# Attention over 16 batches: the next batch's layer norm moved into the projections, a second staging buffer, and TensorE's program written out

### What does this kernel compute?

```python
x = x + attn(layernorm(x), Wq, Wk, Wv, memory, memory_norm, memory_weight)
x = x + xattn(layernorm(x), k, skip, ctx, ctx, 8)     # causal convolution with k
x = x + ffn(layernorm(x), weight, weight_scale, bias)

def attn(x, ...):                  # 4 query sets, 8 heads of 32, 512 rows a batch
    q, k, v = x @ Wq.T, x @ Wk.T, x @ Wv.T
    a_dot = softmax(q_h @ k_h.T / sqrt(32)) @ v_h
    s = elu(q)
    a_mem = s @ memory / (s @ memory_norm)
    w = sigmoid(memory_weight)
    return a_dot * (1 - w) + a_mem * w
```

### What was edited?

Statistics of the next batch go to stages q1 and q2 of the current one, normalisation to q4 and q5, and the four splits to the four tiles of group 6, in turn through two buffers: the old one and the memory of rq, which is free by then. The transposes count on one semaphore per buffer. The filter's splitting in batch 0 goes from GpSimd to VectorE. TensorE's loops over batches and over the tiles of the linear layer are written out; the other engines keep theirs.

```diff
-XN_AT = {(5, 2): 0, (6, 0): 1, (6, 2): 2, (7, 0): 3}
+XN_AT = {(6, 0): 0, (6, 1): 1, (6, 2): 2, (6, 3): 3}
+BN_AT = {"q1": (0, 1), "q2": (2, 3)}
+NORM_AT = {"q4": (0, 1), "q5": (2, 3)}
...
+        halves_of = [xs[:, :, :], rq[:, :, :].bitcast(F16)]
...
     # SyncE
                     if g == 7 and has_next:
                         sp.wait_ge(pr_filled, (b + 1) * 12)
-                        turn(b + 1, xs, 0)
-                        turn(b + 1, xs, 1)
+                        turn(b + 1, halves_of[0], 0)
                     sp.wait_ge(freed, b * FILLS + AT["rows", g])
                     sp.dma_start(qs[3 * DH:3 * DH + 1, 4 * g:4 * g + 4, :], mrow[:, g % 2, :]).then_inc(ms_in[g % 2], 16)
                     if g == 7 and has_next:
-                        turn(b + 1, xs, 2)
-                        turn(b + 1, xs, 3)
+                        for st in range(1, NS):
+                            turn(b + 1, halves_of[st % 2], st)
...
     # GpSimd: the four filter operations leave batch 0
+                    if t == 2 and has_next:
+                        norm_scale(b + 1)
...
-                    if g == 3 and has_next:
-                        norm_scale(b + 1)
...
     # TensorE
-            loop_first_last(pe, nb, 1, batch)
+            for b in range(nb):
+                batch(b, b > 0, b + 1 < nb)
...
     # ScalarE
                         if has_next and (g, t) in XN_AT:
-                            xn_hi(b + 1, xs, XN_AT[g, t])
+                            st = XN_AT[g, t]
+                            act.wait_ge(xT_in[st % 2], 16 * (NS * (b + 1) + 2 * (st // 2)))
+                            if st == 1:
+                                act.wait_ge(sq_done, 8 * (b + 1))
+                            xn_hi(b + 1, halves_of[st % 2], st)
...
     # VectorE, at the end of each projection stage
+                    if has_next:
+                        for st in BN_AT.get(stage, ()):
+                            bn(b + 1, st)
+                        for st in NORM_AT.get(stage, ()):
+                            normalise(b + 1, st)
...
     # VectorE, in the groups
-                        if has_next and g == 3:
-                            bn(b + 1, t)
-                        if has_next and g == 4:
-                            normalise(b + 1, t)
...
     # TensorE in the linear layer
-            quad_loop(pe, nt, tile)
+            for n in range(nt):
+                tile(n, n // 4, n % 4)
```

More of the change, by code:

```diff
@@ L180, in attention_phase @@
         xn_lo_done = sem("a_xn_lo_done")
-        xT_in = sem("a_xT_in")
+        xT_in = [sem(f"a_xT_in{i}") for i in range(2)]
         mem_in = sem("a_mem_in")
         k_in = sem("a_k_in")
+        k_zero = sem("a_k_zero")
         k_step = sem("a_k_step")
@@ L252, in turn @@
                     sp.wait_ge((xn_hi_done, xn_lo_done)[part], n * NS + st + 1)
-                    sp.dma_start_transpose(half[:, :, st * P:(st + 1) * P], halves[:, part, :]).then_inc(xT_in, 16)
+                    sp.dma_start_transpose(half[:, :, st * P:(st + 1) * P], halves[:, part, :]).then_inc(xT_in[st % 2], 16)
             load_rows(0)
@@ L258, in _ @@
             sp.dma_start(kf[:, P:P + D], k).then_inc(k_in, 16)
-            for n in range(len(CHUNKS)):
-                sp.dma_start(w_raw(n), W_rows[:, :, w_columns(n)]).then_inc(w_in[n], 16)
             for c in range(2):
@@ L263, in _ @@
                 sp.dma_start(mem[:, c, DKV:DKV + 1], memory_norm[c * P:(c + 1) * P, :]).then_inc(mem_in, 16)
+            for n in range(len(CHUNKS)):
+                sp.dma_start(w_raw(n), W_rows[:, :, w_columns(n)]).then_inc(w_in[n], 16)
             for st in range(NS):
                 turn(0, first_halves(st), st)
[L266 to L269, removed]
             def store(b, mixes):
@@ L285, in batch @@
                 for n in range(5):
+                    if n == 3 and not has_prev:
+                        for part, half in enumerate((k_hi, k_lo)):
+                            sp.wait_ge(k_step, 2 + part)
+                            sp.dma_start(k_pad[:, part, :], half).then_inc(k_out, 16)
+                        sp.wait_ge(k_out, 32)
                     if n == 1:
@@ L326, in _ @@
             pool.wait_ge(ready, 3)
+            nc.gpsimd.memset(kf[:, 0:P], 0.0).then_inc(k_zero, 1)
             def norm_scale(n):
@@ L333, in _ @@
             norm_scale(0)
[L334 to L343, removed]
             def add_mixed(g, banks):
@@ L407, in batch @@
                 scored = {}
-                pe.wait_ge(xT_in, 32 * NS * (b + 1))
+                for i in range(2):
+                    pe.wait_ge(xT_in[i], 16 * NS * (b + 1))
                 def score_max(g, chunk, c):
@@ L568, in xn_hi @@
                 act.wait_ge(norm_done, n * NS + st + 1)
-                if halves is xs:
-                    act.wait_ge(xT_in, 32 * (n * NS + st))
                 nc.scalar.activation(halves[:, 0, :], xin[:, st, :], ACT.Copy, scale=XN_S).then_inc(xn_hi_done, 1)
@@ L767, in batch @@
                                                 1.0 / (XN_S * W_S), mixw[:, 4:5], ALU.mult, ALU.mult).then_inc(pr_freed, 1)
+                    if has_next:
[3 more added lines that the diff above has]
+                            normalise(b + 1, st)
+                    if stage == "k0" and not has_prev:
+                        dve.wait_ge(k_zero, 1)
+                        dve.wait_ge(k_in, 16)
+                        nc.vector.tensor_tensor(kf[:, P + D:K_W], kf[:, P:K_W - D], kf[:, 3 * P:K_W - D + 2 * P], ALU.add).then_inc(k_step, 1)
+                        dve.wait_ge(k_step, 1)
+                        nc.vector.tensor_scalar(k_hi, kf, T_S, None, ALU.mult).then_inc(k_step, 1)
+                    if stage == "k1" and not has_prev:
+                        dve.wait_ge(k_step, 2)
+                        nc.vector.scalar_tensor_tensor(out=k_lo, in0=kf, scalar=T_S, in1=k_hi, op0=ALU.mult, op1=ALU.subtract).then_inc(k_step, 1)
                     if stage == "k0" and has_prev:
@@ L779, in batch @@
                             mem_mix(3, t)
-                        if has_next and g == 3:
-                            bn(b + 1, t)
-                        if has_next and g == 4:
-                            normalise(b + 1, t)
                         if has_next and (g, t) in XN_AT:
-                            xn_lo(b + 1, xs, XN_AT[g, t])
+                            st = XN_AT[g, t]
+                            xn_lo(b + 1, halves_of[st % 2], st)
                         if t == SUM_AT and g > 0:
```

### What does the profiler show before the change?

How to read it: one execution, slowest core, us unless ns; L and a number is a source line. 1 busy time by engine, 2 the same in 40 slices (tenths; PEclk the granted TensorE clock), 3 DMA queues, 4 the chain that set the end, 5 groups by cost and what they waited for, 6 DMA issues and landing times. The chain is left out here.

```text
span 6901.9 us, 102676 instructions
## 1 busy us (share of the span) xinstructions
PE 6608.0 (96%) x34052; PEld 2972.8 (43%) x34052; DVE 5296.5 (77%) x6953; ACT 2864.0 (41%) x3697; POOL 3554.7 (52%) x1887
## 2 busy tenths in 40 slices
PE   7999999999999999999979999999999999999899
PEld 3433444334443344334434444444444444444344
DVE  6667655676566765667669999999999999999787
ACT  3344333443334433344344444444444444444211
POOL 3455344544345443454456676666676666666100
PEclk9999999999999999999989999999999999999999
DMA  4221122212222122211222222222222222222577
GB/s 115 72 61 34 52 73 70 61 26 63 73 69 62 25 64 73 68 47 39 65 71 83 82 78 80 72 82 83 82 78 79 74 82 83 83 78 75 138 185 174
DMA packets 416882, 527.23 MB, mean 76 GB/s; under 512 B 232240, under 2 KB 333104, under 8 KB 416368
## 3 DMA queue, kind: packets, MB, share of 16 engines
q1 hardware_dynamic: 416368, 520.36, 26.2%
HBM read 305.30 MB, written 147.29 MB: 66 GB/s over the span
## 5 line engine op out<-in xcount | busy, mean ns | idle before, releaser
L377 POOL TENSOR_TENSOR a_base<-a_base,a_probs 128x1024 f32<-128x1024 f32 x512 | 1233.4, 2439 | 735.0 <-ACT a_probs L624 735.0
L1017 POOL TENSOR_TENSOR c_z<-c_z 128x1024 f32<-128x1024 f32 (+1 forms) x512 | 1094.5, 2138 | 846.8 <-DVE c_z L1292 826.6
L701 DVE TENSOR_REDUCE a_max<-a_ps 128x1 f32<-128x512 f32 x2048 | 1322.6, 684 | 187.5 <-PE a_ps L418 185.4
L1080 PE MATMUL c_y<-c_u_hi,c_toe 128*128 128x512 f16 x3584 | 1359.5, 379 | 8.0 <-DVE c_z L1292 4.7
L1081 PE MATMUL c_y<-c_u_lo,c_toe 128*128 128x512 f16 x3584 | 1359.2, 379 | 0.0
L1082 PE MATMUL c_y<-c_u_hi,c_toe 128*128 128x512 f16 x3584 | 1359.1, 379 | 0.0
L624 ACT ACTIVATE a_probs<-a_score 128x1024 f32<-128x1024 f32 x768 | 783.1, 1024 | 466.0 <-PE a_score L500 427.5
L418 PE MATMUL a_ps<-a_ks,a_qs 96*128 96x512 f16 x2048 | 727.8, 387 | 105.4 <-DVE a_max L701 102.1
L1292 DVE TENSOR_TENSOR c_z<-c_y,c_cT 128x512 f32<-128x512 f32 x1024 | 678.5, 682 | 177.3 <-PE c_y L1082 173.0
L1171 ACT ACTIVATE c_u_hi<-c_u 128x1024 f16<-128x1024 f32 x512 | 539.9, 1054 | 593.0 <-DVE c_u L1266 583.5
L1284 DVE TENSOR_TENSOR c_u_lo<-c_u,c_u_hi 128x1024 f16<-128x1024 f32 x512 | 763.9, 1501 | 3.0 <-ACT c_u_hi L1171 3.0
(11 more groups left out here) (151 smaller groups left out, 10487.3 us busy)
## 6 DMA issues: line engine op xcount, KB each, us to landing
c_toe<-toeplitz_halves SPq DMA_DIRECT2D x64, 704.0 KB, 5.4
a_xin<-in_x SPq DMA_DIRECT2D x64, 512.0 KB, 5.3
a_xres<-in_x SPq DMA_DIRECT2D x16, 2048.0 KB, 8.5
a_qs<-a_qk_hi SPq DMA_DIRECT2D x512, 64.0 KB, 2.0
x_rows<-a_xres SPq DMA_DIRECT2D x16, 2048.0 KB, 8.1
c_xr<-x_rows SPq DMA_DIRECT2D x64, 512.0 KB, 6.9
c_cT<-in_ctx_T SPq DMA_DIRECT2D x64, 512.0 KB, 3.7
c_cr<-in_ctx SPq DMA_DIRECT2D x64, 512.0 KB, 5.2
```

The lines of the kernel that those rows point to most:

```text
L377: nc.gpsimd.tensor_tensor(base[:, g % 2, heads, :], base[:, g % 2, heads, :], block_of(g, t)[:, heads, :], ALU.add).then_inc(added, 1)
L701: nc.vector.reduce_max(maxima[:, g % 2, chunk, c:c + 1], bank[:, :], AX_X).then_inc(freed, 1)
L1017: nc.gpsimd.tensor_tensor(zz[:, :, 0:width], zz[:, :, 0:width], zz[:, :, width:2 * width], ALU.add).then_inc(tree_step, 1)
L1080: nc.tensor.matmul(out[:, :], w_hi, hi[:, cols], start=first, stop=False, skip_group_check=True)
```

### How fast was the old version?

| | |
|---|---|
| time, median of 3 runs | 6896.07 us (6888.12 to 6904.9) |
| profiled execution | 6903.68 us, span 6901.9 us |
| PE busy | 6608.0 us, 96% |
| DVE busy | 5296.5 us, 77% |
| ACT busy | 2864.0 us, 41% |
| POOL busy | 3554.7 us, 52% |
| granted TensorE clock, mean | 0.982 |

### What happened to the run time?

The edit saved 0.53% of the run time.

The changed kernel takes 6863.15 us (median of 5 runs, 6853.59 to 6863.66) against 6896.09 us for the kernel before in the same runs: ratio 0.9947, 95% interval 0.9932 to 0.9961, so 33 us faster by the medians (37 by the ratio) where 176 were forecast. The profiled execution took 6853.59 us (span 6851.8), 50 us less than the profiled one of before; it is the fastest of the five, so differences between the two traces come out larger than that between the medians. Mean granted clock 0.986, against 0.982.

The account below looks back on a forecast made before the run. TensorE was taken to bound the attention phase. From 6896 us: less 184 (groups emptied), less 53 (jumps), plus 68 (new stalls and splits, 4.5 a batch), less 7 (feed-forward loop and start) gave 6720 us, range 6660 to 6785.

Parts of the forecast that it names:

- Groups 3 to 5 become undisturbed: Attention phase: emptying the three groups carrying the next batch's preparation saves 12.3 us in each of 15 batches, 184 us.
- The jump back costs 4.1 us and goes, 13 times: Between TensorE's loop passes: writing its program out removes 2.56 us without instructions plus slow matmuls, 53 us in all.
- Normalisation in q4 and q5 costs 3 us a batch: Next batch's projections: new TensorE stalls, at worst 2 us per stage, likely 3 us for both, slow clock included.
- Four splits in group 6 cost ScalarE 1.5 us a batch: Attention group 6: the four splits moved there load ScalarE and cost perhaps 1.5 us.
- The linear layer and the start give 5 to 10 us: Feed-forward loop and kernel start: the loop and filter work taken from GpSimd may give 5 to 10 us more.
- the jump's slow clock: Behind each jump between loop passes: matmuls of 0.63 us for 0.38, with the idle time some 4.1 us.

### Why was the prediction wrong?

**The main cause.** The change did empty the middle groups, and most of what it saved there came back at two new places, the projections from q4 on and group 6, where the moved work keeps VectorE from freeing the PSUM banks that TensorE waits for. From q4 on TensorE runs side jobs between the projection's matmuls, memory products and maxima, whose banks VectorE has to free. With normalisation and statistics put earlier, in the stages k1 to q2, which have no side jobs, TensorE's waits for those banks fell from 94.2 us to 25.3, and the changed kernel fell from 6863 to 6742 us (ratio to the kernel before 0.9770 instead of 0.9947). With GpSimd's sums beside the splits in group 6 cut to 8 of 512 columns, a kernel that leaves out part of the work, it fell to 6791 us (0.9844), with both to 6690 us (0.9695). By that these two losses cost some 174 us; I had forecast 68.

Step by step, from the groups of batch 6 and the projections of batch 7 in the two traces. This batch gained more than the average: its 218.69 us became 212.30, 6.4 us less, where the 15 batches with a successor gained 60.9 us in the attention phase, 4.1 each.

- *Groups 3 to 5 become undisturbed, 12.3 us a batch.* Right: 57.78 to 44.81 us, 13.0 us, at full clock.
- *The jump back costs 4.1 us and goes, 13 times.* Right for the kernel as it was: from the end of a batch's last sums until VectorE takes up the next batch's first projection 10.35 us became 6.13, and the written-out loops alone gave 40 us (ratio 0.9942), against 53 forecast. Wrong as a term of the sum: beside the moved work the writing-out takes the ratio only from 0.9960 to 0.9947, some 9 us and within the intervals, or 21 us in the traces of the attention phase. The 2.5 us of idle time are saved in either case. The slow clock that I had put to the jump is not: with the work moved and the loops kept, TensorE ran at full clock behind ten of the 13 jumps, and writing the loops out beside the moved work raised its busy time by 9.4 us (3024.78 to 3034.18) for the same matmuls, so slow stretches turned up elsewhere. The Trainium skill says in "Runtime: NRT & Kernel Launch", section "Instruction fetch mechanics", that a taken branch breaks the sequential prefetch of instructions, and names this as one reason why kernels prefer full unrolling. The trace agrees as far as it goes: the 2.56 us without instructions are gone with the loop; no run here shows what is fetched in them.
- *Normalisation in q4 and q5 costs 3 us a batch.* This step failed, in its size. From VectorE's work on the result of q4 to that on q6 it took 17.36 us before and 23.77 after, 6.4 us more; over the run the early normalisation gives back 122 us, 8.1 a batch, against 45 in the sum. I had taken 2 us per stage as the worst case and 3 us for both stages as likely. But VectorE had no slack there: in the kernel before TensorE starts the first side job of q5 at 1609.14 us and VectorE, after the low half of q4, turns to it at 1611.98, so the pair's 2.48 us came on top of 2.8 us (the job itself takes 1.03) and fell on TensorE's wait for a bank (2.16 us in q5, 3.11 instead of 0.72 in q6), with a slow clock behind one of them. The pair itself is longer than two single normalisations of 0.81 us: its second takes 1.75 us, with an addition of GpSimd's beside it.
- *Four splits in group 6 cost ScalarE 1.5 us a batch.* This failed in size and in engine. Groups 6 and 7 took 4.2 us more (26.47 to 30.72). It is VectorE, which makes the low half of each split: that takes 1.23 us alone and up to 3.40 us beside GpSimd's sums (1.23, 3.40, 3.37 and 2.15 us in the batch shown), and TensorE's next sums wait 2.63 us for the reciprocal that VectorE makes behind them, and then run slow. A third and fourth staging buffer, which end ScalarE's wait, changed nothing (6857 us). With GpSimd's sums cut to 8 of 512 columns all splits took 1.23 us, and 71 us were saved. That experiment also frees GpSimd itself, so not every microsecond of the 71 must be contention; that the waits of those sums for the reciprocal fell from 40.7 us to 4.3 says that some 36 us of it went through the late splits, and TensorE's busy time fell by another 24 us with the clock. The Trainium skill, "SBUF — State Buffer", section "Who interferes with whom", states that a VectorE instruction with two SBUF inputs contends with a GpSimd instruction that reads SBUF, and calls the ports that the two engines share an exclusive lock. The trace agrees that they contend: the low split has two inputs from SBUF, and takes 1.23 us without GpSimd's sums and 3.40 us beside them. The trace of the kernel before had shown it too, in the spread of the low splits: 1.22 to 3.01 us.
- *The linear layer and the start give 5 to 10 us.* Wrong: the linear layer took 2.3 us longer (457.3 us from the start of its first to that of its last matmul for 455.0). TensorE was busy for 448.9 of the 455.0 us before, so no more than 6 us were there to gain. The first matmul comes at 41.1 us as at 41.0 before, and the first batch's projections end 8.6 us later (132.2 us for 123.6); with normalisation and statistics placed earlier they end at 124.0, so nearly all of this goes with the late normalisation and not with the filter's work.

Without any loss the forecast's terms give 6652 us; with both losses out the kernel takes 6690. So of the 143 us between forecast and result, some 106 (174 less 68) are the two mis-sized losses, and the other 38 or so lie in the terms that I had counted as sure, the jump's slow clock and the linear layer among them. How they divide was not tried.

### What carries over to other kernels?

Work moved off a busy stage belongs where its engine waits *and* frees nothing that the bottleneck needs next: idle time of an engine in a stage is no slack if it falls before the results come and the release after them. Before two engines' work is put side by side, read the spread of the duration, not its median; 1.2 and 3.4 us of the same instruction are two different prices. Add up idle time saved by the parts of a change, but don't add up what the clock gave back with each.

### What was not expected of the hardware?

An idle time of the same length was followed by a slow clock in one place and not in another: 2.56 us at a batch's start before the change, then 0.63 us a matmul, the 1.2 GHz level; 2.51 us there with the work moved alone, then 0.38 us, the 2.4 GHz level. Before the change the slow clock followed all 13 of these idle times, with the work moved alone three of 13. After the change 2.16 us of idle time in q5 were followed by slow matmuls and 3.11 us in q6 were not; with the loops put back it was the other way round, with 2.16 and 3.12 us. So one batch's stages do not tell what one stall costs: the idle time is its sure part, and the clock's part (24 to 53 us in the runs of single parts) showed only over the whole phase.
